# One unrolled program for a scan block and an MLP, with MLP products inside the last scan block

**Profile.** The page is one execution under the profiler, slowest core; times in us unless marked ns, Lnnn a source line. Parts: engine busy times, 40 slices in busy tenths (PEclk is TensorE's granted clock), DMA queues, the critical chain, the costliest instruction groups (busy, mean ns, idle before and its releaser), DMA issues.

```text
span 928.9 us, 11156 instructions
## 1 busy us (share of the span) xinstructions
PE 821.0 (88%) x3624; PEld 659.4 (71%) x3624; DVE 521.9 (56%) x865; ACT 352.6 (38%) x609; POOL 401.8 (43%) x471
## 2 busy tenths in 40 slices
PE   1766999989999877999998999998999998999944
PEld 1554787777777555778886888886888886888833
DVE  5564975775794763264556645337554347433374
ACT  4254555447457432233342333332343332333200
POOL 6125445434434621243445554526545327434223
PEclk9997999999999988989999999998999999999967
DMA  7101001200110208900010100012000101000101
GB/s 250 46 0 46 23 24 35 80 24 23 69 47 23 80 23 287 347 12 12 1 46 13 57 24 24 12 56 68 0 23 23 40 27 46 1 23 12 56 1 45
DMA packets 29391, 47.56 MB, mean 51 GB/s; under 512 B 3104, under 2 KB 11296, under 8 KB 29344
## 3 DMA queue, kind: packets, MB, share of 16 engines
q1 hardware_dynamic: 29344, 46.97, 15.0%
HBM read 38.57 MB, written 8.39 MB: 51 GB/s over the span
## 4 chain that ended last, share of the span: by engine, by line
PE 52%; SPq 3%; DVE 2%; issue 2%; DMA 1%; POOL 1%; ACT 0%; POOLq 0%; DVEq 0%
PE p_g L1255 16%; PE p_u L1255 16%; PE p_m L1269 15%; PE p_f L1246 4%; SPq L1177 2%; SPq L1179 1%; DMA hz<-h_scratch 1%; DVE bn L1528 1%; PE p_f L1323 1%; PE p_x L1228 1%; PE p_x L1237 1%; POOL w_gu L1513 0%; SPq L1187 0%; DVE hr L1686 0%; DVE x L1699 0%
## 5 line engine op out<-in xcount | busy, mean ns | idle before, releaser
L1441 POOL TENSOR_TENSOR split_a<-w_gu,split_a 128x512 fp32r<-128x512 f32 x108 | 163.5, 1534 | 188.3 <-ACT split_a L1347 188.3
L1255 PE MATMUL p_g<-turned_hi,split_a 128*128 128x512 f32 (+1 forms) x448 | 157.5, 413 | 15.1 <-issue 10.0
L1255 PE MATMUL p_u<-turned_hi,split_a 128*128 128x512 f32 (+1 forms) x448 | 149.3, 394 | 4.5 <-DVE m L1636 4.5
L1636 DVE TENSOR_TENSOR m<-p_u,g 128x512 f32<-128x512 f32 x56 | 38.6, 690 | 149.6 <-PE p_u L1255 149.5
L1255 PEld LDWEIGHTS p_g<-turned_hi,split_a 128*128 128x128 f32 x448 | 87.7, 196 | 36.4 <-issue 12.3
L1385 ACT CAST m_hi<-m 128x512 fp32r<-128x512 f32 x56 | 34.8, 621 | 204.7 <-DVE m L1636 204.7
L1255 PEld LDWEIGHTS p_u<-turned_hi,split_a 128*128 128x128 f32 x448 | 85.5, 191 | 23.2 <-DVE m L1636 5.1
L1255 PE MATMUL p_g<-turned_lo,split_a 128*128 128x512 f32 (+1 forms) x224 | 90.3, 403 | 0.0
L1255 PE MATMUL p_u<-turned_lo,split_a 128*128 128x512 f32 (+1 forms) x224 | 88.2, 394 | 0.0
L1269 PE MATMUL p_m<-split_a,m_hi 128*128 128x512 f32 x224 | 87.5, 391 | 0.7 <-DVE split_b L1547 0.7
L1269 PE MATMUL p_m<-split_b,m_hi 128*128 128x512 f32 x224 | 87.4, 390 | 0.0
(11 more groups left out here) (241 smaller groups left out, 1667.8 us busy)
## 6 DMA issues: line engine op xcount, KB each, us to landing
xin<-x SPq DMA_DIRECT2D x8, 512.0 KB, 4.3
xr<-x SPq DMA_DIRECT2D x16, 256.0 KB, 2.6
h_scratch<-xr SPq DMA_DIRECT2D x16, 256.0 KB, 2.0
hr<-h_scratch SPq DMA_DIRECT2D x4, 1024.0 KB, 5.6
x<-x SPq DMA_DIRECT2D x8, 512.0 KB, 4.1
w_gu<-gate SPq DMA_DIRECT2D x7, 512.0 KB, 8.7
w_gu<-up SPq DMA_DIRECT2D x7, 512.0 KB, 9.2
w_dn<-down SPq DMA_DIRECT2D x7, 512.0 KB, 9.4
```

Source lines behind the costliest of these rows:

```text
L1255: ins = nc.tensor.matmul(bank[:, :], l[:, f % 2, k, which, :], zts(r, j, k * BT, BT), start=(n == 0), stop=(n == 3 * KD - 1))
L1441: ins = nc.gpsimd.tensor_tensor(gu_lo[:, f % 2, :, w, :], w_gu[:, :, w, cols], gu_hi[:, f % 2, :, w, :].bitcast(F32), ALU.subtract)
L1636: nc.vector.tensor_tensor(m32[:, :], p_u[:, :], g32[:, :], ALU.mult).then_inc(s["m_made"].sem, 1)
```

**Old kernel.**

| what | value |
|---|---|
| median of 3 runs (lowest, highest) | 932.38 us (927.68, 932.48) |
| profiled execution, time / span | 930.62 / 928.9 us |
| busy share PE, PEld, DVE, ACT, POOL | 88, 71, 56, 38, 43% |
| granted TensorE clock, mean | 0.952 |
| moved by DMA | 47.56 MB, 51 GB/s over the span |
| chain that ended last: PE | 52% of the span |
| gate * up on DVE (L1636) | x56, 690 ns each |
| split of the result on ACT (L1385) | x56, 621 ns each |
| its remainder on DVE (L1638) | x56, 745 ns each |

**Reference program.**

```python
def layer(x):                       # x: (2, 1024, 512) float32
    h = layernorm(x)
    r = h
    h = rmsnorm(h, ln1_w)
    h = r + mamba2(h, ...)          # scan over chunks of 128 rows: 4 heads, state 128, gated, @ w_out.T
    r = h
    h2 = rmsnorm(h, ln2_w)
    mlp = silu(h2 @ gate_w.T) * (h2 @ up_w.T) @ down_w.T      # inner width 1792
    x = x + layernorm(r + mlp)
    z = layernorm(x)
    f = z @ W.T + bias + sum_n scale_n * (z @ lora_A_n.T) @ lora_B_n.T
    return x + layernorm(f)
```

**Modification.** Both programs become one, without hardware loops: the MLP's 56 slices (4 blocks of 14) are written out. Weights no longer stay in SBUF: gate and up come as one contiguous 512 KB tensor per slice through a ring of six buffers, down through a ring of eight, and all are read again for every block. The weight of the second norm is multiplied into the rows, not into the weights. The product silu(gate) * up is written back into the up bank of PSUM, and is split from there, so that the bank comes free with the remainder. Gate and up of slices 0 to 5 of the first MLP block stand in the slots of the last scan block; their down products follow it. The last state update of each sequence is left out, since nothing reads it.

```diff
-        state_space_phase(nc, x, w_in, ..., turned, split, gu)
-        mlp_phase(nc, x, ln2, gate, up, down, ..., turned, split, gu)
...
+        EARLY = 6
+        RING, GU_RAW, DN_RAW, M_RING = 2, 6, 8, EARLY - 1
+        p_g, p_u, p_x, p_f, p_m = p_in[0], p_in[1], p_tr, p_o, [p_d, p_s, p_st, p_y]
...
         def _(sp):
-            def load_piece(c):
-                for n, w in enumerate((gate, up)):
-                    sp.dma_start(w_gu[:, :, n, cols], w[:, cols].rearrange("(k p) f -> p k f", p=P))\
-                        .then_inc(piece_in[c].sem, 16)
+            def load_gu(n):
+                sp.wait_ge(s["gu_lo_made"].sem, s["gu_lo_made"].at(0, n - GU_RAW + 1))
+                sp.dma_start(gu_raw[n % GU_RAW], gate_up[n % FT]).then_inc(gu_in[n % GU_RAW].sem, 16)
+            def load_dn(n):
+                sp.wait_ge(s["dn_lo_made"].sem, s["dn_lo_made"].at(0, n - DN_RAW + 1))
+                sp.dma_start(dn_raw[n % DN_RAW], down[(n % FT) * P:(n % FT + 1) * P, :])\
+                    .then_inc(dn_in[n % DN_RAW].sem, 16)
...
         def _(t):
+            def half(n):
+                n, which = n // 2, n % 2
+                if which == 0:
...
+                    t.wait_ge(s["g_made"].sem, s["g_made"].at(0, n))
+                else:
+                    t.wait_ge(s["m_lo_made"].sem, s["m_lo_made"].at(0, n))
...
             def slot(i, q):
...
                 elif more:
                     project(j, 3 * q - 1)
+                else:
+                    half(3 * q - 2)
                 if (i, q) != FIRST:
                     output(*prior(i, q))
                 if more:
                     project(j, 3 * q)
...
+                if not more and q:
+                    half(3 * q - 1)
+                if not more and q == TILES - 1:
+                    half(3 * q)
                 straight(i, q)
-                new_state(i, q)
+                if keeps_state(i, q):
+                    new_state(i, q)
                 within(i, q)
...
+                if not more:
+                    half(3 * q + (q == TILES - 1))
...
-            body(0, False, True)
-            with nc.tensor.Fori(1, BLOCKS - 1) as j:
-                body(j, True, True)
-            body(BLOCKS - 1, True, False)
+            half(2 * EARLY - 1)
+            output(*FINAL)
+            for n in range(EARLY - 1):
+                down_part(n)
+            for n in range(EARLY, STEPS):
+                step(n)
+            down_part(STEPS - 1)
...
         def _(a):
+            def split_m(n):
+                a.wait_ge(s["m_made"].sem, s["m_made"].at(0, n + 1))
+                a.wait_ge(s["dn_ps"].sem, s["dn_ps"].at(0, n - M_RING + 1))
+                nc.scalar.copy(m_hi[n % M_RING], p_u[:, :]).then_inc(s["m_hi_made"].sem, 1)
...
         def _(v):
-                    nc.vector.tensor_tensor(m32[:, :], p_u[:, :], g32[:, :], ALU.mult).then_inc(s["m_made"].sem, 1)
+                nc.vector.tensor_tensor(p_u[:, :], p_u[:, :], g32[:, :], ALU.mult).then_inc(s["m_made"].sem, 1)
...
+            def low_m(n):
+                v.wait_ge(s["m_hi_made"].sem, s["m_hi_made"].at(0, n + 1))
+                nc.vector.tensor_tensor(m_lo[n % M_RING], p_u[:, :], m_hi[n % M_RING].bitcast(F32), ALU.subtract)\
+                    .then_inc(s["m_lo_made"].sem, 1)
```

More of the change, by code:

```diff
@@ L39 @@
 SEED = 2
-def is_last(j):
-    return isinstance(j, int) and j == BLOCKS
 class Signal:
@@ L62, in seed, with sandwich_program @@
         engine.sem_inc(self.sem, (self.base + done) * self.per)
[L65 to L85, removed]
 def split_passes(hi_l, lo_l, hi_r, lo_r):
     return [(hi_l, hi_r), (hi_l, lo_r), (lo_l, hi_r)]
-def state_space_phase(nc, x, w_in, w_out, conv_w, conv_b, a_log, d_skip, dt_bias, ln1, ln2, gate, up,
-                      h_scratch, turned, split, gu):
+def sandwich_program(nc, x, w_in, w_out, conv_w, conv_b, a_log, d_skip, dt_bias, ln1, ln2, gate_up, down,
+                     lora_a, lora_b, w_ffn, ffn_bias, lora_coef, h_scratch, out):
     with ExitStack() as ctx:
@@ L145, in state_space_phase @@
         mhalf = sb("mhalf", [P, TILES])
+        ln2_row, g32 = sb("ln2_row", [P, D_MODEL]), sb("g32", [P, BT])
+        D = D_MODEL
+        STEPS = BLOCKS * FT
+        LAST = BLOCKS - 1
+        EARLY = 6
+        RING, GU_RAW, DN_RAW, M_RING = 2, 6, 8, EARLY - 1
+        GU = 2 * KD * P
+        gu_hi, gu_lo = ([wide[:, (2 * r + n) * GU:(2 * r + n + 1) * GU] for r in range(RING)] for n in range(2))
+        dn_hi, dn_lo = ([wide[:, 2 * RING * GU + (2 * r + n) * D:2 * RING * GU + (2 * r + n + 1) * D] for r in range(RING)]
+                        for n in range(2))
@@ new lines, in sandwich_program @@
+        z3, fo = (front[:, after_cx + (TILES + n) * D:after_cx + (TILES + n + 1) * D] for n in range(2))
+        x1 = xr
+        hz = zs[:, ZS:ZS + 2 * D].rearrange("p (n d) -> p n d", n=2)
+        lo_a, lo_b = (zs[:, ZS + (2 + n) * D:ZS + (3 + n) * D] for n in range(2))
+        bias = flat(mix[:, :, :])
+        we_hi = [flat(v[:, n, :, :]) for v in (c_split, att_split) for n in range(2)]
+        we_lo = [flat(s_split[:, a, n, :, :]) for a in range(2) for n in range(2)]
+        z3t_hi, z3t_lo = (y_split[:, n, :, :] for n in range(2))
@@ new lines, in sandwich_program @@
+        coef = sb("coef", [P, 1])
+        bn2 = sb("bn2", [P, 4, TILES, 6])
+        mv2 = sb("mv2", [P, 4, TILES, 2])
+        tmp = sb("tmp", [P, 4, 4, TILES])
+        scl = sb("scl", [P, 4, 2, TILES])
+        end_z3, end_fo = ([front[:, (n * TILES + u) * D:(n * TILES + u + 1) * D] for u in range(TILES)] for n in range(2))
+        end_hi, end_lo = ([wide[:, (n * TILES + u) * D:(n * TILES + u + 1) * D].rearrange("p (k t) -> p k t", k=KD)
+                           for u in range(TILES)] for n in range(2))
@@ L147, in state_space_phase @@
+        H, N1, N2, N3 = range(4)
+        HALF = TILES // 2
+        Z3_AT = {4 + 2 * u: u for u in range(TILES)}
+        F_AT = {5 + 2 * u: u for u in range(TILES)}
+        OUT_AT = {6 + 2 * u: u for u in range(TILES)}
+        STORE_AT = {7 + 2 * u: u for u in range(TILES)}
+        LORA_AT = {7 + k: k for k in range(KD)}
+        Z2_NORM = [{7: 0, 8: 1, 10: 2, 11: 3}, Z3_AT, Z3_AT, {}]
+        Z2_TURN = [{f + 1: u for f, u in at.items()} for at in Z2_NORM]
         bn = sb("bn", [P, TILES, 6])
@@ L192, in bank, with seed_all, split_w, zts @@
             return p_in[(g + 1) % 2]
+        def seed_all(engine, first, second):
+            for v in first.values():
+                v.seed(engine)
+            for n, v in second.items():
+                v.seed(engine, n in TURNED_ALREADY)
+        def split_w(v):
+            return v.rearrange("p (k w c) -> p k w c", k=KD, w=2)
+        def zts(t, j, first, count):
+            return t[:, (j % 2) * KD * BT + first:(j % 2) * KD * BT + first + count]
+        def zt_tile(t, j, u):
+            return zts(t, j, 0, KD * BT).rearrange("p (k t) -> p k t", k=KD)[:, :, u * P:(u + 1) * P]
+        def keeps_state(i, q):
+            return (i, q) < (BLOCKS - 1, TILES - BATCH)
         def cxs(i, first, count):
@@ new lines, in load_tile, with load_hr, load_x1 @@
+            def load_tile(j, u):
+                sp.wait_ge(s["z2_ps"].sem, s["z2_ps"].at(j, u - 1))
+                sp.dma_start(hz[:, u % 2, :], h_scratch[j * TILES + u]).then_inc(hz_in[u % 2].sem, 16)
+            def load_hr(j):
+                sp.dma_start(hr, h_scratch[j * TILES:(j + 1) * TILES].rearrange("u p d -> p u d")).then_inc(hr_in.sem, 16)
+            def load_x1(j):
+                for b in range(BATCH):
+                    sp.dma_start(x1[:, b * CPB:(b + 1) * CPB, :], x_blocks[b, j]).then_inc(x1_in.sem, 16)
@@ L240, in _ @@
+            out_done.seed(sp)
             load_x(0)
@@ new lines, in linear @@
+            def linear(j, u):
+                t.wait_ge(we_lo_made.sem, we_lo_made.at(0, 1))
+                t.wait_ge(s["z3_lo_made"].sem, s["z3_lo_made"].at(j, u + 1))
+                t.wait_ge(s["f_made"].sem, s["f_made"].at(j, u))
+                n = 0
+                for k in range(KD):
+                    for l, r in split_passes(z3t_hi, z3t_lo, we_hi, we_lo):
+                        ins = nc.tensor.matmul(p_f[:, :], l[:, k, :], r[k], start=(n == 0), stop=(n == 3 * KD - 1))
+                        n += 1
+                ins.then_inc(s["f_ps"].sem, 1)
@@ new lines, in step @@
+            def step(n):
+                j, f = n // FT, n % FT
+                half(2 * n)
+                half(2 * n + 1)
+                down_part(n - 1)
+                if j == 0 and f in LORA_AT:
+                    k = LORA_AT[f]
+                    t.wait_ge(lora_scaled.sem, lora_scaled.at(0, 1))
+                    if k:
+                        t.wait_ge(lora_added.sem, lora_added.at(0, k))
+                    else:
+                        t.wait_ge(s["h_made"].sem, s["h_made"].at(LAST))
+                    nc.tensor.matmul(p_f[:, :], lo_a[:, k * P:(k + 1) * P], lo_b, start=True, stop=True)\
```

(193 more changed lines are left out.)

945 lines of the change are left out of this document (341 added, 604 removed).

**Forecast.** TensorE, busy 88% of the span, was taken as the bound: 932 - 21 (hand-over) - 1 (state updates) - 16 (loop) = 894 us, with about 4 us set against it for new waits: 898 us, range 886 to 913.

**Effect.** The edit saved 3.7% of the run time.

The changed kernel takes 895.52 us (median of 4 runs, 891.66 to 900.52) where the kernel before takes 930.03 us: a ratio of 0.9634, 95% interval 0.9572 to 0.9695. The forecast was 898 us, 886 to 913.

A forecast was written before the change was run, and what follows sets the result against it.

The forecast's parts named there:

- two large terms: Matmuls TensorE fails to issue at the hand-over, 21 us, and at the MLP's hardware loop, 16 us.
- What bounds the kernel: Whole kernel: TensorE bounds it, busy 88% of the span; an undisturbed MLP matmul takes 0.217 us.
- the 98 missing matmuls: Hand-over, 330 to 360 and 390 to 400 us: 86 matmuls where 184 would fit, 21 us, nearly all filled.
- The hardware loop, 16 us: MLP loop: 3.39 us issue wait at entry, then lowered clock, 5.2 us a boundary; unrolling saves 16 us.
- three such boundaries: Entry, repeat and exit of the MLP's hardware loop, all claimed to vanish when unrolled: 16 us.
- The hand-over, 22 us with the dropped state updates: Last scan block to first MLP slices: twelve early products and weights streamed ahead save 21 us; dropped updates about 1 us.
- 1 us for the two dropped state updates: Scan: two state updates that nobody reads go, 6 matmuls, about 1 us saved.
- New waits, 4 us: MLP slices: up bank free only after multiply, split and remainder, covered by 24 matmuls unless VectorE's side work intervenes; about 4 us lost.
- The weights read four times: MLP weights: four-fold reads add some 33 MB over 520 us, far below the 239 GB/s seen in the hand-over.

**Why the prediction was right, and where its reasons were wrong.**

The number was right: 898 us forecast, 895.5 us measured. That it came out so close is in part luck. Of its two large terms one had the wrong cause, the other the right place and partly the wrong cause, and a loss that it did not foresee made up the difference: without that loss the changed kernel takes 885.2 us, just below the range of 886 to 913.

Two stretches are named below. The hand-over runs from the last projection of the scan to VectorE's gate-times-up multiply of the 14th slice of the MLP; the three block changes lie between that and the multiply of the 56th, the last. A plain slice is one with its 36 matmuls alone.

- **What bounds the kernel.** The forecast counted the matmuls that TensorE fails to issue. That held: after the change TensorE waits 4.2 us between the last scan projections and the last MLP slice, and the granted clock there is 1.00 but for one stretch of 10 us at 0.83. Its price of a matmul, 0.217 us from 46 in 10 us, is a little low, since that count takes in matmuls that only reach into the stretch: a plain slice of the old kernel takes 8.16 us, 0.2267 us a matmul, and the 98 missing matmuls of its largest term are 22 us and not 21.
- **The hardware loop, 16 us: wrong cause, nearly the right size.** The forecast took a wait of 3.39 us at the loop's entry, and the lowered clock behind it, as the cost of the loop, and counted it three times. The step that failed was "unrolled, three such boundaries vanish". With the loops of the old kernel written out and nothing else, it took 928.13 us against 931.25 us, and a wait of 2.92 us at each of the three block starts stayed, at the first of them with 25 matmuls in 10 us at a clock of 0.83. The gaps do vanish in the changed kernel, but because it also puts the norms of the finished block one slice later, which neither the description nor the printed diff says: before, GpSimd stood idle for 11.6 us until VectorE had the statistics for those norms, and the remainder of the third slice's weights, which TensorE needs, stood behind them in GpSimd's order. **That shift is the largest cause found of the measured gain of 34.5 us: made alone in the old kernel, loops kept, it took 905.89 us against 929.79 us, a gain of 23.9 us.** 16.2 us of it lie at the three block changes, 5.4 us each, the rest in the hand-over, where another wait, on VectorE, went with it (see the hand-over below). The shift was not taken back in the changed kernel; there TensorE has no wait at any block change.
- **The Trainium skill on loops.** The runs show 3 us for writing out the loops of all five engines. The Trainium skill, Runtime: NRT & Kernel Launch, section "Instruction fetch mechanics", says that a taken branch to instructions that are not at hand makes the engine fetch them first, and names this as a reason to unroll. The runs agree in the direction; that the 3 us are fetches is not shown, and the three long waits at the block starts were not this.
- **The hand-over, 22 us with the dropped state updates: right place, 27.0 us measured, other shares.** The forecast gave nearly all of it to the twelve products, gate and up of six slices, that fill the last scan block. With these put behind the scan and the rest of the change kept, the kernel took 904.5 us: they are worth some 9 us, 5.3 us by the trace. Another 7.7 us are a wait that the forecast had not read: VectorE stood 13.4 us in front of the statistics of the next block's rows, whose load was queued behind all the weights, with the multiply of the fourth slice behind it. Those rows loaded first, in the old kernel alone, took it to 922.5 us against 929.8. The shift of the norms takes the same wait away, so the two gains are not to be added. The remaining 14 us (181.1 against 167.1 us for the hand-over, without the early products) come with weights that are there when the MLP starts, with no second program to start, and with what else the change does there; these were not taken apart. In the old trace TensorE waits 5.1 us in front of the first MLP product, and 350 to 360 us hold 17 matmuls at a clock of 0.66; in the kernel with the early products behind the scan that wait is absent, and the same 10 us hold 45. The forecast's 1 us for the two dropped state updates was not measured by itself.
- **New waits, 4 us: none seen; a slower matmul in their place.** The up bank, held until the remainder is made, delays nothing: TensorE has no wait at all from 400 to 850 us. But each plain slice takes 8.33 us and not 8.16. Within the changed kernel the cause is a 128-byte tensor allocated ahead of the tensors that the gate and up products stream: with it moved behind them, the changed kernel takes 885.2 us and not 895.5. The 95% intervals of the ratios to the old kernel do not meet, 0.9473 to 0.9565 against 0.9572 to 0.9695. This loss of 10.3 us is what the wrong reasons were balanced by: 6.3 us of it lie between slices 14 and 56, where the shift alone had gained 16.2 and the whole change gained 8.8. Why that start matters stays open: the old kernel with all its operands shifted by 128 bytes kept its 8.16 us.
- **The weights read four times: right.** 79.89 MB moved and not 47.56, and no wait comes of it.
- **The end, not forecast.** Behind the last slice the changed kernel takes 44.2 us and not 47.6. Its two variants take 43.5 and 44.8 us, those of the old kernel 45.9 to 47.4; the cause was not sought.

The single runs need not add up: shift of the norms 23.9, loops 3.1, early products 9.0, less 10.3 for the operand's start, is 25.7 of 34.5 us. What is missing, 8.8 us, is less than the 14 us of the hand-over and the 3.4 us at the end that no run isolates: parts of the change overlap there, and single traces of the hand-over scatter by some us.

**What to carry to other kernels.**

When a fast engine waits, look in the order of the engine that feeds it for what stands ahead of the awaited operation: an off-path norm that waits for its inputs holds up all that is queued behind it, and one place later in the order can be worth most of what a large change around it gains. A wait that the profile calls "issue" is not shown to be an instruction's or a loop's cost. Undo the named part of a change alone before the gain is put down to it, and compare the spacing of undisturbed matmuls before and after, since a small tensor placed elsewhere can change it.

**What the runs showed of the hardware.**

- The start of a streamed operand can set the spacing of matmuls. In the changed kernel a slice of 36 matmuls of 512 columns took 8.33 us with the streamed tensors 128 bytes further on and the weights unmoved, and 8.16 us without these 128 bytes. In the old kernel it took 8.16 us, also with streamed tensors and weights both 128 bytes further on.
- Transfers that kept the DMA engines busy did not slow TensorE. In the changed kernel with its early products behind the scan, 45 matmuls stand in 10 us at a DMA share of 1.05 (397 GB/s), and 45 at 0.07. The Trainium skill, SBUF — State Buffer, section "SBUF: two separate sides", says that engines and DMA reach SBUF by separate ports and cannot slow each other; the trace agrees.
- A wait of about 3 us cost TensorE more than itself: the 10 us that hold a wait of 2.92 us held 25 matmuls at a granted clock of 0.83, 21 fewer than 46, or 4.8 us at the 0.2267 us of a plain slice.
- The same program reached the last projection of its scan anywhere from 289.3 to 296.2 us in four traces. The traces of before and after, whose programs do the same work there, show how the clock can shift such a mark: 180 to 200 us hold 23 + 43 and 20 + 35 matmuls, at granted clocks of 0.83 and 0.83, and of 1.00 and 0.66. Both have two waits there (1.7 and 2.4 us before, 1.7 and 3.6 us after), and the clock falls behind each of them before, behind the second alone after.
